# The last key's shares turned by VectorE and moved with the probabilities

## The edit

VectorE turns the last column of probabilities, read 32 times over, in blocks of 32x32 into new columns of `turned`. The 16 transfers carry rows of 2304 bytes where they carried 2048. `out_move` takes the spread shares from the moved buffer `PTx` instead of from PSUM. In the loop `tail_diag` and `tail_share` are gone; for the last pair both stay. Two waits are added ahead of the transfers, one wait is taken out of `attend`.

```diff
-        turned = R.put("turned", [P, 4, 2, 2, HG, T])
+        PART = (2 * 2 * HG + 2) * T
+        turned = R.put("turned", [P, 4, PART])
...
-        PT = R.put("PT", [P, G, 2, 2, HG, T])
+        PTx = R.put("PTx", [P, G, PART])
...
+        PT = PTx[:, :, 0:PART - 2 * T].rearrange("p g (c b r t) -> p g c b r t", c=2, b=2, r=HG)
+        tail_in_place = PTx[:, :, PART - 2 * T:PART].rearrange("p g (b t) -> p b g t", b=2)
+        turned6 = turned[:, :, 0:PART - 2 * T].rearrange("p q (c b r t) -> p q c b r t", c=2, b=2, r=HG)
+        turned_tail = turned[:, :, PART - 2 * T:PART].rearrange("p r (b t) -> p b r t", b=2)
...
                 wait_alone(sp, p_turned, 2 * p + 2)
+                wait_alone(sp, tail_put, p + 1)
                 if not (isinstance(p, int) and p == 0):
                     wait_alone(sp, o_filled, p)
+                    wait_alone(sp, otail_made, p)
                 for kq in range(4):
                     for g in range(G):
-                        sp.dma_start(PT[kq * Q32:(kq + 1) * Q32, g], turned[g * Q32:(g + 1) * Q32, kq]).then_inc(pt_in, 16)
+                        sp.dma_start(PTx[kq * Q32:(kq + 1) * Q32, g, :], turned[g * Q32:(g + 1) * Q32, kq, :]).then_inc(pt_in, 16)
...
             def attend(p, par, biased):
-                pe.wait_ge(ptdiag_made, p + 1)
                 pe.wait_ge(v_made, 4 * p + 4)
                 pe.wait_ge(pt_in, 256 * p + 256)
                 pe.wait_ge(s_biased, biased)
                 pe.sem_inc(passed, 1)
-                tail_share(bank[4])
                 heads(bank[4], par, 0)
                 heads(bank[4], par, 1).then_inc(o_filled, 1)
...
+            def tail_turned_(p):
+
+                dve.wait_ge(norm_done, 2 * p + 2)
+                dve.transpose(turned_tail, Pn[:, :, :, SF].unsqueeze(3).to_broadcast([P, 2, HG, T])).then_inc(tail_put, 1)
...
-                dve.tensor_tensor(otail[:], o[:, 2 * G * T:4 * G * T].rearrange("p (b g t) -> p b g t", b=2, g=G),
+                share = o[:, 2 * G * T:4 * G * T].rearrange("p (b g t) -> p b g t", b=2, g=G)
+                dve.tensor_tensor(otail[:], share if at_end else tail_in_place,
                                   vtailT[:, bass.ds(2 * p, 2), :].unsqueeze(3).to_broadcast([P, 2, G, T]), ALU.mult
                                   ).then_inc(otail_made, 1)
...
                 scan(p)
                 norm(p, 1)
-                tail_diag(p)
+                tail_turned_(p)
                 probs_turned(p, 1)
```

More of the change, by code:

```diff
@@ L108, in perceiver_kernel @@
         kT = R.put("kT", [P, G, 2, S])
-        turned = R.put("turned", [P, 4, 2, 2, HG, T])
-        p_at = R.at = kt_at + 4 * G * TOK + 128
+        PART = (2 * 2 * HG + 2) * T
+        turned = R.put("turned", [P, 4, PART])
+        p_at = R.at = kt_at + 4 * G * TOK + 1152
         Pn = R.put("Pn", [P, 2, HG, S])
-        PT = R.put("PT", [P, G, 2, 2, HG, T])
+        PTx = R.put("PTx", [P, G, PART])
         m_at = R.at
@@ L211, in perceiver_kernel @@
             sem(n) for n in ("pt_filled", "pt_made", "ptdiag_made", "o_filled", "otail_made", "o_moved"))
+        tail_put = sem("tail_put")
         p_turned, pt_in, pt_last = sem("p_turned"), sem("pt_in"), sem("pt_last")
@@ L455, in _ @@
             pool.wait_ge(s_biased, 8 * NPAIR)
-            pool.wait_ge(ptdiag_made, NPAIR)
+            pool.wait_ge(ptdiag_made, 1)
             for u in range(2):
@@ L690, in _ @@
             pe.transpose(bank[2][0:1, 0:P], wtop[:], ident[:]).then_inc(wtop_filled, 1)
-            pe.wait_ge(ptdiag_made, NPAIR)
+            pe.wait_ge(ptdiag_made, 1)
             pe.wait_ge(pt_made, 2)
@@ L1226, in probs_turned @@
                 dve.wait_ge(norm_done, 2 * p + b + 1)
-                dve.transpose(turned[:, :, :, b].rearrange("p q c r t -> p r c q t"),
+                dve.transpose(turned6[:, :, :, b].rearrange("p q c r t -> p r c q t"),
                               Pn[:, b, :, 0:SF].rearrange("p r (c q s) -> p r c q s", c=2, q=4)).then_inc(p_turned, 1)
+            def tail_turned_(p):
+                dve.wait_ge(norm_done, 2 * p + 2)
+                dve.transpose(turned_tail, Pn[:, :, :, SF].unsqueeze(3).to_broadcast([P, 2, HG, T])).then_inc(tail_put, 1)
             def tail_diag(p):
```

## The computation

```python
q = (query @ Wq.T + bq)   # 32 batch elements x 32 queries, 16 heads of 32
k = (key @ Wk.T + bk)     # 32 x 257 keys
v = (value @ Wv.T + bv)
scores = jnp.einsum('bhtd,bhsd->bhts', q, k) * scale
scores = scores + _relative_bias(rel_emb, T, S)
scores = jnp.where(attn_mask, scores, -jnp.inf)
weights = jax.nn.softmax(scores, axis=-1)
out = jnp.einsum('bhts,bhsd->bhtd', weights, v)
return out.transpose(0, 2, 1, 3).reshape(B, T, D_MODEL) @ Wo.T + bo
```

## Baseline

| what | value |
| --- | --- |
| time, median of 3 (lowest to highest) | 722.55 us (722.12 to 722.57) |
| the profiled execution: its time, its span | 722.39 us, 720.6 us |
| busy: PE, PEld, DVE, ACT, POOL | 701.3, 530.1, 406.3, 328.9, 247.0 us |
| share of the chain that ended last: PE | 89% |
| the 32x32 turn, L1227, 128x1024, mean | 1242 ns |
| transfers `PT<-turned`: number, size, issue to landing | 240, 64.0 KB, 2.0 us |
| transfers `w_scan<-in_ffn_w` (4608 bytes a partition): size, landing | 576.0 KB, 3.8 us |
| transfers `w_int<-in_ffn_w` (4096 bytes a partition): size, landing | 512.0 KB, 3.7 us |

### One profiled run, no edit

One profiled execution on the slowest core, in us unless ns is written; L12 is line 12 of the kernel. 1 busy time (PEld: TensorE's weight loads), 2 busy tenths in 40 slices (PEclk: granted clock), 3 DMA queues, 4 the chain that ended last, 5 costly groups with the idle time before them and its releaser, 6 DMA issues.

```text
span 720.6 us, 17184 instructions
## 1 busy us (share of the span) xinstructions
PE 701.3 (97%) x6777; PEld 530.1 (74%) x6777; DVE 406.3 (56%) x800; ACT 328.9 (46%) x643; POOL 247.0 (34%) x195
## 2 busy tenths in 40 slices
PE   8999999999999999999999999899999899999996
PEld 7887787777778778777777877447655478888885
DVE  5735447337535634744554465475487876666564
ACT  5435345435336444543543443312566755554551
POOL 2721642652563364256236427101874000000000
PEclk9999999999999999999999999999999999999999
DMA  8440523433442442343335264000020044446431
GB/s 330 166 176 5 152 77 115 121 86 110 112 120 91 118 129 76 112 117 98 109 99 153 72 228 130 5 2 0 1 89 2 29 114 141 140 134 203 147 115 60
DMA packets 29479, 77.20 MB, mean 107 GB/s; under 512 B 6016, under 2 KB 8704, under 8 KB 26368
## 3 DMA queue, kind: packets, MB, share of 16 engines
q1 hardware_dynamic: 28720, 74.55, 34.0%
q10 hardware_dynamic: 720, 2.10, 0.8%
HBM read 58.80 MB, written 2.10 MB: 85 GB/s over the span
## 4 chain that ended last, share of the span: by engine, by line
PE 89%; DVE 4%; ACT 3%; issue 1%; POOL 1%; DMA 1%; DVEq 0%; POOLq 0%; ACTq 0%
PE bank L491 68%; PE bank L719 4%; PE bank L779 4%; PE bank L529 3%; PE bank L554 3%; PE bank L546 1%; PE bank L767 1%; PE bank L755 1%; PE bank L751 1%; DVE xres L1146 1%; POOL ctxT L399 1%; ACT pbd L1033 1%; PE bank L670 1%; DMA wk_s<-in_wk 1%; PE bank L641 1%
## 5 line engine op out<-in xcount | busy, mean ns | idle before, releaser
L491 PE MATMUL bank<-ctxT,wkT 128*128 128x512 f32 x768 | 188.0, 397 | 0.5 <-POOL ctxT L399 0.2
L491 PE MATMUL bank<-wvT,ctxT 128*128 128x512 f32 x768 | 176.9, 389 | 0.0
L491 PEld LDWEIGHTS bank<-ctxT,wkT 128*128 128x128 f32 x768 | 140.6, 188 | 42.0 <-issue 12.0
L491 PEld LDWEIGHTS bank<-wvT,ctxT 128*128 128x128 f32 x768 | 144.1, 188 | 29.8
L1205 DVE TENSOR_TENSOR Pn<-bank,biasmask 128x257 f32<-128x257 f32 x128 | 45.5, 419 | 165.4 <-PE bank L529 165.4
L427 POOL TENSOR_TENSOR biasmask<-relbias,maskf 128x1028 f32<-128x1028 f32 x32 | 70.1, 2211 | 176.5 <-DVE turned L1227 174.9
L491 PE MATMUL bank<-xn3T,wT 128*128 128x512 f32 x384 | 93.8, 396 | 1.4 <-DVE wT L1347 0.9
L897 ACT COPY V<-bank 128x512 f32<-128x512 f32 x64 | 37.6, 588 | 108.0 <-PE bank L491 107.8
L491 PEld LDWEIGHTS bank<-xn3T,wT 128*128 128x128 f32 x384 | 71.8, 188 | 20.0 <-DVE wT L1347 1.7
L892 ACT ACTIVATE kT<-bank,biases 128x512 f32<-128x512 f32 x64 | 44.0, 689 | 86.4 <-PE bank L491 54.3
L399 POOL TENSOR_TENSOR ctxT<-ctxs,ctxT 128x2048 fp32r<-128x2048 f32 x15 | 69.1, 4604 | 8.1 <-ACT qT L931 8.1
(11 more groups left out here) (149 smaller groups left out, 834.6 us busy)
## 6 DMA issues: line engine op xcount, KB each, us to landing
ctxs<-in_ctx SPq DMA_DIRECT2D x15, 1024.0 KB, 4.8
PT<-turned SPq DMA_DIRECT2D x240, 64.0 KB, 2.0
w_int<-in_ffn_w SPq DMA_DIRECT2D x24, 512.0 KB, 3.7
w_scan<-in_ffn_w SPq DMA_DIRECT2D x16, 576.0 KB, 3.8
w_int<-in_ffn_w SPq DMA_DIRECT2D x24, 256.0 KB, 2.7
xres<-in_x_bt SPq DMA_DIRECT2D x2, 1024.0 KB, 12.9
xres<-in_x_tb SPq DMA_DIRECT2D x1, 2048.0 KB, 8.4
masku<-in_mask SPq DMA_DIRECT2D x16, 64.2 KB, 4.1
```

What stands on the lines that cost most here:

```text
L491: ins = pe.matmul(dst, lhs(a), rhs(b), start=first and n == 0, stop=last and n == len(passes) - 1)
```

## Measured

The kernel now needs 0.72% less time.

The changed kernel takes 717.38 us, the median of four runs (716.12 to 719.43), against 722.48 us for the kernel before beside it: a ratio of 0.9928, with an interval of 0.9913 to 0.9942. It is 5.1 us faster.

A forecast was written before the change was run, and what follows sets the result against it. The prediction took TensorE to bound the pair loop: 14 attends x 0.45 us = 6.3 us saved, nothing counted for the attend behind the loop. It expected 716.2 us, between 714.2 and 720.0; faster by over 0.2%: 0.85.

The forecast's parts named there:

- 32 small matmuls in each step: TensorE, pair loop: products spreading the last key's shares lie on the chain; removing them from 14 attends saves 6.3 us.
- the chain's 0.58 us for the piece: TensorE's chain of waits: length of the 32 products there, upper end of the 0.42 to 0.58 us saved per step.
- the turn of a column read 32 times over: VectorE: an estimated 0.3 to 0.45 us replaces the 0.42 us multiplication, so the second loop does not grow.
- the longer rows: Transfers carry an eighth more; their issue, 10.03 us before, ends near 240, ahead of the attend at 244.35.
- Transfers in more pieces: Strongest way to slower: issue doubles to 20 us, attend waits some 5 us per step, about 785 us; slower: 0.06.
- a turn that takes 1 us: Milder rival: the repeated column's turn uses up the 0.24 us and the gain, about 722 us; within 0.2%: 0.09.
- the one attend behind the loop: Attend after the pair loop, where TensorE waits for other engines: nothing counted for it.
- the step on the second loop: Loop through GpSimd's low half and the next keys also runs through TensorE, so it moves forward by the same amount.
- the 0.24 us: From the end of GpSimd's low half of the next context (237.54) to the first keys needing it (237.78).

## Review

### Why the prediction was right, and the step of it that failed

The main cause of the measured outcome is what the prediction named: 32 small matmuls in each step, on TensorE, the engine that sets the step. The whole change shortened the loop over the pairs, from the first scores of the first pair to those of the last one, from 382.61 to 377.40 us; leaving out these matmuls alone, with nothing else changed, shortened it to 377.41 (717.83 us in all, against 717.38); putting them back into the changed kernel made it 382.82. Their size was right too: the attend of a step (the weighted sum over the values) is 0.45 us shorter, and 14 of them are 6.3 us. It had been read from the track of the weight loads, 0.42 us from the first load of the products to the first load of the next group; the chain's 0.58 us for the piece was too much, and that the prediction settled on 0.45 between the two it gave no reason for.

That the turn of a column read 32 times over would cost no more than the multiplication that it replaces was right: it runs 0.45 us and delays the next turn by 0.37, the multiplication by 0.35. That the longer rows would come in time was right as well, with room to spare: the issue of 16 transfers did not grow with the rows (10.02 us, 10.03 before) and ended 5.5 us ahead of the attend. Transfers in more pieces, the way to a slower kernel, did not come. Neither did a turn that takes 1 us. For the one attend behind the loop it counted nothing; it is 0.45 us shorter too (1.23 us against 1.68), but in the profiled run a longer stop of TensorE (0.92 us against 0.17) takes that back.

What failed is the step on the second loop, from VectorE over GpSimd back to the matmuls that make the next keys. The prediction argued that it shortens by the same amount, since ScalarE's second half of the exponentials waits for the keys behind the attend. The trace of the changed kernel shows that in every second step only. In these VectorE's norm of the pair's second batch element starts 9.60 us after TensorE's scores of that element, 0.45 less than before. In the others ScalarE loads a table first, 1.28 us; the first norm starts late, and VectorE then works without a pause through turn, output and a scan of the feed-forward weights of 1.34 us. The second norm starts when VectorE is through, 10.15 us after the scores, as in the kernel before (10.14), though the attend is shorter. The room there was, 25.45 us of the step against 25.31 that this loop needs where a table is loaded, was 0.14 us; the 0.24 us that the prediction took for it, from the end of GpSimd's work to the start of the keys, also holds the hand-over between the engines, some 0.12 us. So the keys wait 0.31 us at the head of six steps, each behind a step with a load, that did not wait before, and 1.9 of the 6.3 us go back. That leaves 4.4. That the loop gained 5.2 us is luck in part: two stops of TensorE, of a cause that stays open and that the prediction does not speak of, became 0.8 us shorter. The 5.1 us of the whole kernel agree with it within the spread of the runs, some 3 us, to which a granted clock that differs from run to run adds.

Two runs show this cause. With the scan moved ahead of the first norm, into the time in which VectorE waits for the late exponentials, the long steps of 25.31 us became 25.00, as the others, and the loop took 375.30. With ScalarE's loop written out, so that a table is loaded only at its first exponential, the keys waited just once, 0.29 us in the step behind that load; the short and the long steps became 25.0 us alike, and the loop took 375.45. The Trainium skill's page "ScalarE activation tables: per-element evaluation and per-set limits", section "Table sets in the compiler and the runtime", says that table loads are placed block by block; the trace agrees, one load at the head of each of seven passes of two steps, and a single one in the loop written out.

The prediction read one step of the timeline and took it for all, though its ScalarE lines, that of a step without a load, and its VectorE lines, that of a step with one, belong to two kinds of step.

### What to carry to other kernels

Before you take a piece from the engine that sets a loop, measure the second-longest loop in every kind of step the program has, from the same starting point (here the second scores), and not only how far its end lies from the wait: part of that distance is the hand-over. A loop written in passes of two steps has two kinds of them as soon as anything is done once a pass, and the gain of a cut is the smaller one in the step where the other path does not run through the cut. Work without a deadline, like the scan, belongs where its engine waits anyway.

### What the runs showed of the hardware

A table load of 1.28 us delayed the ScalarE instructions behind it by as much: the first of them starts 2.28 us after the scores with a load (213.58 to 215.86) and 0.98 without one (238.90 to 239.88), 1.30 us apart. The Trainium skill's page "ScalarE: Activation LUTs", section "What ACT_TABLE_LOAD costs", gives 1283 ns for the load, as measured here, and another 1380 ns for a drain. The trace shows no such drain: in the kernel before, a load behind the loop starts at 578.96, where the activation ahead of it ends (578.74, 0.21 us long), and the next activation starts at 580.26, 1.30 us after the load.

TensorE's granted clock fell for a while in some runs, of the kernel before too (0.996 in its run of 725.21 us). In the profiled run of the changed kernel this came behind the last attend, where TensorE had been nearly idle. Stretches of one us of that trace: from and to, length, time in which TensorE was busy (and its instructions), granted clock, DMA share and GB/s.

```profile
454.00:455.00 1.00, 0.30 (x16) 1.00 0.00 0
455.00:456.00 1.00, 0.05 (x4) 1.00 0.00 0
456.00:457.00 1.00, 1.00 (x2) 0.65 0.00 0
457.00:458.00 1.00, 1.00 (x2) 0.50 0.09 16
458.00:459.00 1.00, 1.00 (x2) 0.50 0.00 0
459.00:460.00 1.00, 1.00 (x3) 0.64 0.00 0
460.00:461.00 1.00, 1.00 (x4) 1.00 0.00 0
```

At 0.50, the level of 1.2 GHz, the weight loads of the output projection start 0.85 us apart instead of 0.43, and the part from there to the end is 1.45 us longer than in the profiled run of the kernel before (261.62 against 260.17), where the clock stayed at 1.00 between 450 and 470 us. Ahead of the fall, `heads` of the last pair had stopped for 0.92 us, where it stopped for 0.17 in the kernel before. The profiled run with the products put back stopped there for 0.17 us too, and its clock fell to 0.50 all the same (461 to 462 us); so it did with ScalarE's loop written out (454 to 456). From the output projection to the end these two took 262.0 and 262.2 us, and the profiled runs with the scan moved and with the products left out, where the clock stayed at 1.00 from 440 to 470 us, 260.4 and 260.5. Why these stops, which the trace only calls issue, come where they do stays open, and so does what decides in which run the clock falls.
